# Decay exponentials moved behind the first value block, operand renewals reordered, four operands made ahead, and filler products on TensorE

### What does this kernel compute?

```python
h = take(W, ids) + (take(lora_A, ids, axis=1) x lora_B) * 2.0          # 2048 tokens, 512 wide
x = layernorm(h)
q, k, v = silu(x @ w_qkv)            # 16 heads of 128
# lightning attention over blocks of 64 with decay exp(-s * distance) of each head
out = norm_w * (out * rsqrt(mean(out * out) + 1e-6))
h = h + (sigmoid(x @ w_gate) * out) @ w_out
x = layernorm(h)
h = h + (silu(x @ w_g) * (x @ w_u)) @ w_down                            # 2048 hidden
```

### Which lines change?

ScalarE writes the decay tables after value block 0 instead of ahead of it, and issues its first loads later. It does the last of the four first weight splits behind the first row tile, and VectorE the last two likewise. GpSimd's fourth gather moves ahead of the masking of the tables, and in the slots that renew for gen 1 and gen 2, GpSimd decays the queries ahead of the low part of B22 and of the next unit's sums. For gen 3, B11, T2, T3 and B21 get buffers of their own (`xl_hi`, `xl_lo`, in the place of attention tiles); their high parts are made in chunks 12 to 14, the low parts of B11 and B21 in chunks 13 and 14, those of T2 and T3 by GpSimd instead of VectorE in chunk 15. Twelve, four times one, four and two products of the identity with itself are put on TensorE among the first tiles.

```diff
+        xl_hi, xl_lo = sb("xl_hi", [P, 4, 2, BLOCK], F32R), sb("xl_lo", [P, 4, 2, BLOCK], F32R)
...
+        def operand(x, gen):
+            at = {B11: 0, T2: 1, T3: 2, B21: 3}
+            if gen == 3 and x in at:
+                return xl_hi[:, at[x]], xl_lo[:, at[x]]
+            return xs_hi[:, x], xs_lo[:, x]
...
+        AHEAD = {12: (B11,), 13: (B21, T3), 14: (T2,)}
+        LOW_AHEAD = {13: B11, 14: B21}
...
 # GpSimd
             gather(2)
+            gather(3)
             for h in range(HEADS):
                 pool.wait_ge(tab_exp, h + 1)
...
-            gather(3)
...
-                unit_sums(n + 1)
-                if renew is not None:
-                    low_x(B22, quadrant(xraw, 1, 1), renew)
+                if renew is None:
+                    unit_sums(n + 1)
...
                 decay_queries(c, 1)
                 decay_queries(c, 0)
+                if renew is not None:
+                    low_x(B22, quadrant(xraw, 1, 1), renew)
+                    unit_sums(n + 1)
...
-                        low_unit(c.unit + 1, lambda: low_x(B11, quadrant(xraw, 0, 0), renew))
-                        low_x(B21, quadrant(xraw, 1, 0), renew)
+                        low_unit(c.unit + 1, lambda: low_x(T2, staged(renew % 2, T2), renew))
+                        low_x(T3, staged(renew % 2, T3), renew)
                         low_x(T1, staged(renew % 2, T1), renew)
                         low_x(B22, quadrant(xraw, 1, 1), renew)
...
+                if isinstance(j, int) and half == 0 and j in LOW_AHEAD:
+                    k2 = LOW_AHEAD[j]
+                    low_x(k2, quadrant(xraw, {B11: 0, B21: 1}[k2], 0), 3)
...
 # ScalarE
+            act.wait_ge(const_step, 2)
             for x in range(KC):
                 act.dma_start(v_raw[:, x, :], v_w[0, x]).then_inc(v_loaded_w[x], DMA)
...
-            for x in range(KC):
+            for x in range(KC - 1):
                 split_v(x, 0)
             for c in range(BT):
                 first_lora_rows(c)
+                if c == 0:
+                    split_v(KC - 1, 0)
...
             keep_first_raw()
-            act.wait_ge(exponents, 4)
-            act.wait_ge(slope_in, DMA)
-            for h in range(HEADS):
-                decay_table(h)
...
             act.wait_ge(consts_in, DMA)
-            for m in range(2 * GROUPS):
+            v_block(0)
+            act.wait_ge(exponents, 4)
+            act.wait_ge(slope_in, DMA)
+            for h in range(HEADS):
+                decay_table(h)
+            for m in range(1, 2 * GROUPS):
                 v_block(m)
...
-                if gen is not None:
-                    renew(T2, gen, u)
...
-                if carried:
-                    o_high(c.s - 1, 1, f_mul, 2 * (u - 2 * UNITS))
...
-                if gen is not None:
-                    for x in (B11, T3):
-                        renew(x, gen, u)
...
-                        for x in (B21, T1, T4, B22):
+                        for x in (T1, T4, B22):
                             renew(x, gen, u)
...
-                    if gen is None:
-                        o_high(c.s, 1, f_mul, 2 * (u - 2 * UNITS) + 2)
+                    o_high(c.s, 1, f_mul, 2 * (u - 2 * UNITS) + 2)
+                    if isinstance(j, int) and half == 0:
+                        for x in AHEAD.get(j, ()):
+                            renew(x, 3, None)
...
 # VectorE
-            for x in range(KC):
+            for x in (0, 1):
                 split_v(x, 0)
             first_lora_low(0)
+            for x in (2, 3):
+                split_v(x, 0)
...
             def carry_chunk(y):
-                f_multiply(Chunk(CHUNKS - 1, 0), 1)
                 low_x(T4, staged(1, T4), 3)
-                dve.wait_ge(f_mul, 2 * CHUNKS)
...
-                if gen is not None:
-                    low_x(T2, staged(gen % 2, T2), gen)
...
-                if gen is not None:
-                    low_x(T3, staged(gen % 2, T3), gen, (0,))
...
-                if gen is not None:
-                    low_x(T3, staged(gen % 2, T3), gen, (1,))
-                    return
...
 # TensorE
+            def idle_products(count):
+                for _ in range(count):
+                    nc.tensor.matmul(B[:, 0:P], ident[:, :], ident[:, :], start=True, stop=True)
+
             pe.wait_ge(const_step, 3)
+            idle_products(12)
             for c in range(BT):
                 first_lora_rows(c)
                 first_delta(c)
+                idle_products(1)
             pe.wait_ge(h_ready, BT)
+            idle_products(4)
             turn_lora_rows(1)
+            idle_products(2)
             pe.wait_ge(aT_ready, BT + 1)
             deltas(v_banks)
             turn_xn(0)
```

More of the change, by code:

```diff
@@ L127, in build @@
         b_raw = b_full[0:PARTS, :]
-        v_toks = sb("v_toks", [P, 2, 2, BLOCK])
+        with ExitStack() as attention:
+            v_toks = sb("v_toks", [P, 2, 2, BLOCK], at=attention)
+            gates = sb("gates", [P, 4, BLOCK], at=attention)
+            q_dec, k_tok, scores, sq = (sb(n, [P, 2, BLOCK], at=attention) for n in ("q_dec", "k_tok", "scores", "sq"))
+        xl_hi, xl_lo = sb("xl_hi", [P, 4, 2, BLOCK], F32R), sb("xl_lo", [P, 4, 2, BLOCK], F32R)
         kk, qq = sb("kk", [P, 2, BLOCK]), sb("qq", [P, 2, BLOCK])
-        gates = sb("gates", [P, 4, BLOCK])
         u2, u3 = sb("u2", [P, BLOCK]), sb("u3", [P, BLOCK])
         sg = sb("sg", [P, 2, BLOCK])
-        q_dec, k_tok, scores = (sb(n, [P, 2, BLOCK]) for n in ("q_dec", "k_tok", "scores"))
-        o, sq = sb("o", [P, 2, BLOCK]), sb("sq", [P, 2, BLOCK])
+        o = sb("o", [P, 2, BLOCK])
         o_hi, o_lo = sb("o_hi", [P, 2, BLOCK], F32R), sb("o_lo", [P, 2, BLOCK], F32R)
@@ L559, in low_x @@
                 pool.wait_ge(x_hi_done[x], x_made(x, gen))
-                minus(xs_lo[:, x, 0, :], raw[:, 0, :], xs_hi[:, x, 0, :].bitcast(F32))
-                minus(xs_lo[:, x, 1, :], raw[:, 1, :], xs_hi[:, x, 1, :].bitcast(F32)).then_inc(x_ready[x], 1)
+                hi, lo = operand(x, gen)
+                minus(lo[:, 0, :], raw[:, 0, :], hi[:, 0, :].bitcast(F32))
+                minus(lo[:, 1, :], raw[:, 1, :], hi[:, 1, :].bitcast(F32)).then_inc(x_ready[x], 1)
             pool.wait_ge(const_step, 2)
@@ L729, in high_x @@
             def high_x(x, raw, gen):
-                nc.scalar.copy(xs_hi[:, x, :, :], raw).then_inc(x_hi_done[x], 1)
+                nc.scalar.copy(operand(x, gen)[0], raw).then_inc(x_hi_done[x], 1)
             def cast_c(u, after=True):
@@ L880, in renew @@
                 raw = {B11: quadrant(xraw, 0, 0), B21: quadrant(xraw, 1, 0), B22: quadrant(xraw, 1, 1)}
-                act.wait_ge(prod, PRODUCTS * u + ORDER.index(product_of[x]) + 1)
+                if u is not None:
+                    act.wait_ge(prod, PRODUCTS * u + ORDER.index(product_of[x]) + 1)
                 if x in raw:
@@ L957, in _, with f_slot @@
             slot(2 * PAIRS - 1, 1, 1, gen=2)
-            def f_slot(j, half, late=NOTHING, gen=None, carried=False):
+            def f_slot(j, half, late=NOTHING, gen=None):
                 c = Chunk(j, half)
@@ L1025, in _ @@
             f_slot(CHUNKS - 1, 0, gen=3)
-            f_slot(0, 1, carried=True)
-            with act.Fori(1, CHUNKS - 1) as j:
+            with act.Fori(0, CHUNKS - 1) as j:
                 f_slot(j, 1)
@@ L1418, in f_slot @@
                 add_x22(u, qq[:, 1, :])
-                if carried is carry_chunk:
-                    o_low(c.s - 1, 0)
                 add_x21(u, qq[:, 0, :])
-                if carried is carry_chunk:
-                    o_low(c.s - 1, 1)
-                if gen is not None:
-                    low_x(T2, staged(gen % 2, T2), gen)
                 if not c.first and not c.second:
@@ L1567, in _, with unit @@
                 v_block(m)
-            def unit(u, gen=None, behind_p7=None):
+            def unit(u, gen=None, behind_p7=None, last=False):
                 for n, bank in zip(ORDER, (A, B, C, A, B, C, B)):
@@ L1588, in unit @@
                         pe.wait_ge(x22_done, u + 1)
-                    w, x = W_OF[n], X_OF[n]
+                    w, (x_hi, x_lo) = W_OF[n], operand(X_OF[n], 3 if last else 0)
                     for kc in range(2):
-                        last = product(bank[:, :], (w_hi[:, w, kc * P:(kc + 1) * P], w_lo[:, w, kc * P:(kc + 1) * P]),
-                                       (xs_hi[:, x, kc, :], xs_lo[:, x, kc, :]), kc == 0 and n not in (P2, P3), kc == 1)
-                    last.then_inc(prod, 1)
+                        done = product(bank[:, :], (w_hi[:, w, kc * P:(kc + 1) * P], w_lo[:, w, kc * P:(kc + 1) * P]),
+                                       (x_hi[:, kc, :], x_lo[:, kc, :]), kc == 0 and n not in (P2, P3), kc == 1)
+                    done.then_inc(prod, 1)
                     if n == P7 and behind_p7 is not None:
@@ L1723, in f_slot @@
                 third = isinstance(j, int) and j == 2 and half == 0
```

(2 more changed lines are left out.)

### What does the profiler show before the change?

How to read it: one execution, slowest core, us unless ns; L and a number is a source line. 1 busy time by engine, 2 the same in 40 slices (tenths; PEclk the granted TensorE clock), 3 DMA queues, 4 the chain that set the end, 5 groups by cost and what they waited for, 6 DMA issues and landing times.

```text
span 1619.6 us, 24979 instructions
## 1 busy us (share of the span) xinstructions
PE 1584.4 (98%) x8000; PEld 1331.0 (82%) x8000; DVE 1082.6 (67%) x1722; ACT 730.5 (45%) x1257; POOL 987.6 (61%) x999
## 2 busy tenths in 40 slices
PE   5999999999999999999999999999999999999998
PEld 3878788888888888788888888887778887788887
DVE  5624126666666666666677657677998788877877
ACT  6433335444444446344545553563434434333332
POOL 4100137656666677777677666778786668666552
PEclk9999999999999999999999999999999999999999
DMA  5844522211221121222213212214121111411111
GB/s 174 235 140 153 169 94 79 59 62 49 71 65 56 61 71 62 72 89 65 88 56 99 62 55 67 71 52 134 55 98 53 53 47 43 157 58 45 52 58 65
DMA packets 97389, 133.41 MB, mean 82 GB/s; under 512 B 6128, under 2 KB 45040, under 8 KB 97312
## 3 DMA queue, kind: packets, MB, share of 16 engines
q1 hardware_dynamic: 95456, 127.05, 24.9%
q0 software_dynamic: 1280, 4.33, 0.9%
q10 hardware_dynamic: 576, 1.05, 0.2%
HBM read 100.93 MB, written 31.47 MB: 82 GB/s over the span
## 4 chain that ended last, share of the span: by engine, by line
PE 88%; DVE 5%; POOL 3%; ACT 1%; issue 1%; DMA 1%; SPq 0%; POOLq 0%; ACTq 0%; DVEq 0%
PE bank_b L1481 7%; PE bank_b L1483 7%; PE bank_b L1482 7%; PE bank_a L1481 5%; PE bank_a L1483 5%; PE bank_a L1482 5%; PE bank_c L1481 4%; PE bank_c L1483 4%; PE bank_c L1482 4%; PE bank_st L1630 3%; PE bank_kv L1481 2%; PE bank_st L1482 2%; PE bank_st L1481 2%; PE bank_st L1483 2%; PE bank_kv L1482 2%; PE bank_kv L1483 2%
## 5 line engine op out<-in xcount | busy, mean ns | idle before, releaser
L477 POOL TENSOR_TENSOR w_lo<-wsum,w_hi 128x512 fp32r<-128x512 f32 x160 | 215.3, 1346 | 124.1 <-ACT w_hi L736 81.1
L483 POOL TENSOR_TENSOR wsum<-wraw 128x256 f32<-128x256 f32 x80 | 61.3, 766 | 280.7 <-DMA wraw<-attn_w 224.6
L477 POOL TENSOR_TENSOR w_lo<-wraw,w_hi 128x512 fp32r<-128x512 f32 (+1 forms) x160 | 165.3, 1043 | 56.8 <-ACT w_hi L741 34.0
L1481 PE MATMUL bank_b<-xs_hi,w_hi 128*128 128x512 f32 x480 | 188.6, 393 | 5.3 <-DVE qq L1248 3.9
L1483 PE MATMUL bank_b<-xs_hi,w_lo 128*128 128x512 f32 x480 | 188.2, 392 | 0.0
L1482 PE MATMUL bank_b<-xs_lo,w_hi 128*128 128x512 f32 x480 | 187.7, 391 | 0.0
L846 ACT CAST o_hi<-o 128x512 fp32r<-128x512 f32 x128 | 79.0, 617 | 138.0 <-DVE o L1391 97.3
L1481 PE MATMUL bank_a<-xs_hi,w_hi 128*128 128x512 f32 x320 | 128.8, 403 | 0.0
L1481 PE MATMUL bank_c<-xs_hi,w_hi 128*128 128x512 f32 x320 | 124.7, 390 | 2.1 <-issue 2.1
L1270 DVE TENSOR_TENSOR o_lo<-o,o_hi 128x512 fp32r<-128x512 f32 x128 | 124.9, 986 | 1.9 <-ACT o_hi L846 1.2
L1483 PE MATMUL bank_a<-xs_hi,w_lo 128*128 128x512 f32 x320 | 124.9, 390 | 0.0
(11 more groups left out here) (319 smaller groups left out, 4313.7 us busy)
## 6 DMA issues: line engine op xcount, KB each, us to landing
wraw<-attn_w SPq DMA_DIRECT2D x48, 512.0 KB, 3.7
v_store<-v_out SPq DMA_DIRECT2D x64, 256.0 KB, 2.3
v_toks<-v_store SPq DMA_DIRECT2D x32, 512.0 KB, 3.6
wraw<-ffn_w SPq DMA_DIRECT2D x32, 512.0 KB, 3.7
ow_raw<-wo SPq DMA_DIRECT2D x32, 256.0 KB, 2.6
ow_raw<-wd SPq DMA_DIRECT2D x32, 256.0 KB, 2.6
v_raw<-v_w SPq DMA_DIRECT2D x28, 256.0 KB, 4.3
tab<-t_store SPq DMA_DIRECT2D x32, 128.5 KB, 3.2
```

The source lines that it names most:

```text
L477: return nc.gpsimd.tensor_tensor(to, x, y, ALU.subtract)
L483: nc.gpsimd.tensor_tensor(wsum[:, 2, :], wraw[:, 1, 0:256], wraw[:, 1, 256:512], ALU.add).then_inc(w_sum, 1)
L1481: nc.tensor.matmul(to, w[0], x[0], start=start, stop=False, skip_group_check=True)
```

### What were the times without the change?

| what | before |
|---|---|
| median of 3 runs | 1621.11 us (1618.1 to 1621.23) |
| the profiled execution | 1621.43 us, its span 1619.6 us |
| TensorE busy | 1584.4 us, 98% |
| ACT / DVE / POOL busy | 730.5 / 1082.6 / 987.6 us |
| chain that ended last | PE 88%, DVE 5%, POOL 3% |
| TensorE busy from 0 to 10 us | 0.01 us |
| TensorE busy from 34 to 37 us | 0.00 us |
| mean granted clock, 37 to 41 and 41 to 44 us | 0.75 and 0.76; 1.00 in the next stretches |
| TensorE busy from 590 to 660 us | 67.30 us |
| TensorE busy from 1370 to 1400 us | 27.61 us |

### Did it help?

The edit hardly moved the run time (+0.19%).

The changed kernel takes 1622.65 us, the median of 12 runs (1621.74 to 1624.21), against 1619.36 us of the kernel before in the same runs (12, 1616.64 to 1621.38): ratio 1.0019, 95% interval 1.0011 to 1.0027. It is slower by about 3 us. Its profiled execution took 1622.52 us with a span of 1620.8 us. The profiled execution of before, at 1621.43 us, lay 2 us above the median of its kernel, so a comparison of the two traces shows only about 1.2 us of the difference.

What follows compares the result with a forecast made beforehand. TensorE was taken to bound the kernel, busy 1584.4 of 1619.6 us, leaving only idle time and slow stretches to win. The sum was 1621.1 + 0 (start) - 3 (gen 1, gen 2) - 3.5 (gen 3) = 1614.6 us, range 1609.5 to 1619.5.

Steps and rivals of the forecast that it cites:

- The renewals: At gen 1, gen 2 and gen 3: about 3 us less waiting on qq, about 3.5 us less behind acc.
- The start comes to 0, within 2 us: First tiles: the exponentials' wait moves from the second normalisation to block 2's rows; net 0, within 2 us either way.
- The slow matmuls come behind it: Start, TensorE: slow matmuls, 0.43 us instead of 0.24, follow the moved wait for block 2's rows; not priced separately.
- Two splits later bring the first tiles forward by 1.3 us: Start, VectorE: two of four splits move behind the first row tile, bringing the first tiles forward by about 1.3 us.
- The fillers mostly fall into waiting time and bring some tenths: Start, TensorE: the fillers mostly use waiting time and gain some tenths of a us.
- At gen 1 and gen 2 about 3 of the 3.9 us on qq go: VectorE waits for decayed queries behind GpSimd's low parts, 2.0 us each; queries first saves about 3 of 3.9 us.
- At gen 3 about 3.5 us go: Gen 3 renewal: four operands ready and VectorE relieved remove about 3.5 of the 4.4 us wait behind acc.
- The strongest way to the slower side: Exponentials hold TensorE longer and slow (5 us); GpSimd's delayed work turns renewal gains into weight waits; near 1626 us.

### Why was the prediction wrong?

The prediction was 1614.6 us (1609.5 to 1619.5), a gain of 6.5 us; measured was 1622.65 us against 1619.36 us before, a loss of 3.3 us. The main cause is the start, the first 50 us or so. Its new order was put at no cost, and it cost 4 us: with the whole start of before put back the changed kernel took 1618.69 us. The moved exponentials are enough for that: putting the sixteen exponentials behind value block 0, with the one gather that would else wait for them, made the kernel before 4 us slower (1624.2 us, ratio 1.0025, interval 1.0014 to 1.0037). The renewals, put at a gain of 6.5 us, are the second miss: alone they gave 1.0 us (ratio 0.9994, interval 0.9985 to 1.0003), which can't be told from none. Some 2 us of their shortfall come from a place that the prediction did not look at, where the new operands lie in memory. Together, 4 us and 5.5 us make up the 9.8 us between the gain forecast and the loss measured, within the noise.

- **The start comes to 0, within 2 us.** This step failed; it cost 4.1 us in the traces, read at the first recurrence step of the state on VectorE, which comes at 238.8 us instead of 234.7. The mechanism was foreseen: TensorE's wait moves from the normalised rows of block 1 to the rows of block 2. Its size was not. TensorE turned (transposed) those rows at 48.22 us, not at 46 to 47, because the last value tile of block 0 left ScalarE at 39.71 us and not near 37; the table load, the exponentials and the casts behind it then took 8.5 us, no more than the prediction had left for them. The turn is 1.2 us later than before, and the wait was 6.3 us where the old one was 3.7.
- **The slow matmuls come behind it.** The prediction named them and gave them no price in its sum. They are the larger part: the turn took 1.06 us instead of 0.44, and the twelve matmuls behind it 5.07 us, about 2.3 us more than at 0.23 us each. The granted clock was at 0.50 from 44 to 52 us, where before it was at about 0.75 from 37 to 44 us; TensorE had stood idle before both. The Trainium skill, page "TensorE: Matmul & The Clock Gate", section "Wait — 56ns, not 53.3ns?", gives 426.7 ns from start to start for 512 columns at the lower clock; the 0.43 us of this trace agree. Thirteen more filler products put into the wait were followed by a tile of 4.0 us, but a kernel with the same wait and none of them had one of 4.1 us, so that fillers help there is not shown.
- **Two splits later bring the first tiles forward by 1.3 us.** They came 0.3 us earlier (9.99 to 9.71 us). VectorE was no longer what they waited for: the gathered rows were, whose cast began at 9.24 us after a wait of 0.64 us for the DMA, where before it began at 8.51 us.
- **The fillers mostly fall into waiting time and bring some tenths.** They brought nothing. Four of them delay the turn of block 1's rows, and the first value tile starts at 25.68 instead of 24.86 us. With all fillers out of the changed kernel it still started at 25.32 us, and the kernel took 1622.28 us, 0.4 us less. The costs of the start do not add up, though. With only the exponentials put back the kernel still took 1622.3 us, 3.6 us more than with the whole start of before: TensorE waited 3.6 us for the rows of block 1 again, and the slow stretch behind that wait lasted longer than before (granted clock 0.57 from 37 to 41 and 0.50 from 41 to 44 us). Which of the other edits of the start, fillers, loads, splits or gather, does this was not separated.
- **At gen 1 and gen 2 about 3 of the 3.9 us on qq go.** The wait on `qq` went, to 0.3 us, but the time did not come. GpSimd works in order and its work stayed the same, so TensorE met it one step later: waits for `ow_lo` came instead, 4.8 us in all, the longest 2.3 us. TensorE's idle time from 590 to 720 us is 3.0 us before and 3.1 us after. The 3.3 us that the trace does show gained over the attention go with the clock: the profiled run of before has stretches at 0.84 (650 to 660 us) and 0.83 (690 to 700 us), about 1.6 us each by estimate, and that of the changed kernel has none. The change does not surely remove them: with the same order of GpSimd and the exponentials put back, the clock was 0.83 from 690 to 700 us. GpSimd's order alone on the kernel before gave 0.9 us in the median, interval from 0.16% faster to 0.02% slower.
- **At gen 3 about 3.5 us go.** The wait on `acc` fell from 4.4 to 0.7 us, but other waits grew; TensorE's idle time from 1340 to 1400 us fell from 4.9 to 2.8 us, so 2.1 us came. The step was mis-sized. And it was given back. The four operands made ahead lie at byte 158,976 and 175,360 of the partition, a multiple of 256, while their weights lie 128 bytes past one, and each matmul on them takes 0.233 us from start to start instead of 0.227. Over 384 matmuls that is 2.4 us. With these operands alone moved by 128 bytes a chunk of the feed-forward took 15.12 us again instead of 15.28, which shows the pace. The kernel took 1620.83 us (ratio 1.0010, interval 1.0001 to 1.0019) instead of 1622.65 (1.0011 to 1.0027); the intervals overlap.
- **The strongest way to the slower side.** Its first half, TensorE held longer and slow for several matmuls, is what came, with 4 us where it said 5. Its second half, waits for weights in place of the renewals' gain, came as the waits for `ow_lo`: they took back the gain on `qq` and no more.

The rest of the difference is small and partly not assigned: in the profiled runs the last sum of VectorE starts at 1615.77 us, 0.1 us earlier than before, and yet the span ends 1.2 us later, behind the output stores, whose seven issues took 4.61 us instead of 3.98.

### What carries over to other kernels?

Work that an in-order engine does "behind" the block it used to delay stands ahead of the next block: before moving it, look up what the next engine needs from that queue, and add the slow TensorE stretch that may follow the new wait: here it was 2.9 of 4.1 us. When a waiting time differs between two single profiles, compare the granted clock there first, since executions of one kernel differ in it. A wait that goes because one queue was reordered comes back at the next product of the same queue, unless the queue's work shrinks. When a tile gets a new place, look at its start address relative to the tile it is multiplied with, and compare the start-to-start time of its matmuls with the others: over 384 matmuls, 6 ns on each were worth 2.4 us, as much as the last renewal had gained.

### What did the runs show of the hardware?

Start addresses changed the pace of matmuls whose 512-column moving operand is float32r. With both operands at the same remainder of 256 bytes the starts were 0.227 us apart, with different remainders 0.233 us. The changed kernel's trace has both within one tile: `v_hi`, `v_lo`, `xb_hi` and `xb_lo` start at a multiple of 256, `xs_hi` and `xs_lo` 128 bytes past one.

```profile
173.95 0.39 PE L1487 MATMUL bank_st<-v_lo,xb_hi 128*128 128x512 f32 x1
174.18 0.39 PE L1488 MATMUL bank_st<-v_hi,xb_lo 128*128 128x512 f32 x1
174.40 0.39 PE L1486 MATMUL bank_st<-v_hi,xb_hi 128*128 128x512 f32 x1
174.63 0.39 PE L1487 MATMUL bank_st<-v_lo,xb_hi 128*128 128x512 f32 x1
174.85 0.40 PE L1488 MATMUL bank_st<-v_hi,xb_lo 128*128 128x512 f32 x1
175.09 0.40 PE L1486 MATMUL bank_st<-v_hi,xs_hi 128*128 128x512 f32 x1
175.33 0.40 PE L1487 MATMUL bank_st<-v_lo,xs_hi 128*128 128x512 f32 x1
175.56 0.39 PE L1488 MATMUL bank_st<-v_hi,xs_lo 128*128 128x512 f32 x1
175.79 0.39 PE L1486 MATMUL bank_st<-v_hi,xs_hi 128*128 128x512 f32 x1
176.02 0.39 PE L1487 MATMUL bank_st<-v_lo,xs_hi 128*128 128x512 f32 x1
```

From 173.95 to 174.85 us four steps take 0.90 us, 0.225 each; from 175.09 to 176.02 us four take 0.93 us, 0.233 each. Moving the attention and feed-forward tiles that lie behind the constants by 128 bytes, the value weights left where they were, made the kernel 8 us faster than the changed one (1614.43 us), with a chunk of 14.95 us instead of 15.28. With the value weights placed so as well it took 1611.96 us. Only the remainders 0 and 128 were tried, so whether equal remainders are what counts, rather than some other relation of the two addresses, is inferred from these pairs; the cause in the hardware is open.

Switching ScalarE from Silu to Exp cost 1.31 us here: the last Silu ended at 39.71 us, the load ran from 39.73 to 41.01 us, and the first Exp began at 41.02 us. The Trainium skill, page "ScalarE: Activation LUTs", section "What ACT_TABLE_LOAD costs", states about 1283 ns for the load, with which the trace agrees, and 1380 ns more for a drain, of which this switch shows none: the Exp begins 0.01 us behind the load. Here the measurement decides.
